# A four-layer metaformer on one core: paired units, skip additions on VectorE, and norms cut into steps between a MoE's units

**Trace summary.** The page is one execution under the profiler, slowest core; times in us unless marked ns, Lnnn a source line. Parts: engine busy times, 40 slices in busy tenths (PEclk is TensorE's granted clock), DMA queues, the critical chain, the costliest instruction groups (busy, mean ns, idle before and its releaser), DMA issues.

```text
span 500.4 us, 9065 instructions
## 1 busy us (share of the span) xinstructions
PE 371.1 (74%) x3258; PEld 194.8 (39%) x3258; DVE 422.6 (84%) x1512; ACT 210.6 (42%) x398; POOL 141.9 (28%) x127
## 2 busy tenths in 40 slices
PE   2848669947797656799997993880369969448996
PEld 1434423314236523356664662260133323114554
DVE  4788987598979988879999999888885497897997
ACT  1642024412401121478885883330034434217994
POOL 1720040040000000078885884011020003711552
PEclk9978779977887858799998997777579987559999
DMA  8700000000000000000000000000000000100000
GB/s 351 298 1 0 1 1 2 0 2 0 0 0 1 0 1 1 0 2 4 1 3 1 2 3 2 0 1 1 0 2 0 1 0 9 27 9 2 12 14 22
DMA packets 2860, 9.73 MB, mean 19 GB/s; under 512 B 512, under 2 KB 1152, under 8 KB 2688
## 3 DMA queue, kind: packets, MB, share of 16 engines
q1 hardware_dynamic: 1296, 5.21, 2.6%
q10 hardware_dynamic: 1008, 3.42, 1.7%
q0 software_dynamic: 512, 0.53, 0.5%
HBM read 8.63 MB, written 0.52 MB: 18 GB/s over the span
## 4 chain that ended last, share of the span: by engine, by line
DVE 32%; PE 17%; issue 7%; ACT 1%; DVEq 0%; ACTq 0%
DVE res L805 13%; PE bank L1232 3%; PE bank L1261 2%; DVE hx L1131 2%; PE bank L1196 2%; PE bank L1233 2%; DVE bst L616 2%; DVE rs L1116 1%; DVE rs L1130 1%; PE bank L1522 1%; PE bank L1520 1%; PE bank L1287 1%; DVE xt L601 1%; DVE kvx_mem L815 1%; DVE xn L632 1%
## 5 line engine op out<-in xcount | busy, mean ns | idle before, releaser
L1196 PE MATMUL bank<-xs 128*128 128x512 f16 x242 | 76.8, 486 | 61.0 <-DVE bst L616 56.0
L326 POOL TENSOR_TENSOR kvx_mem<-kvx_mem 128x512 f16<-128x512 f32 x64 | 74.0, 1159 | 120.7 <-ACT kvx_mem L459 120.7
L805 DVE SCALAR_TENSOR_TENSOR res<-bank,rp,res 128x64 f32<-128x64 f32 x384 | 83.4, 291 | 2.2
L1196 PEld LDWEIGHTS bank<-xs 128*128 128x128 f16 x242 | 28.1, 120 | 105.4 <-DVE bst L616 57.6
L1261 PE MATMUL bank<-w_high,kvx_mem 128*128 128x64 f16 x768 | 58.4, 194 | 2.3 <-POOL kvx_mem L326 1.7
L1261 PE MATMUL bank<-w_low,kvx_mem 128*128 128x64 f16 x768 | 58.1, 194 | 0.0
L1261 PEld LDWEIGHTS bank<-w_high,kvx_mem 128*128 128x128 f16 x768 | 50.8, 98 | 13.8 <-POOL kvx_mem L326 2.0
L1232 PE MATMUL bank<-xs,w_high 128*128 128x512 f16 x128 | 51.5, 402 | 4.6 <-DVE kvx_mem L815 4.6
L377 ACT ACTIVATE xt<-xn 128x256 f16<-128x256 f32 x32 | 11.6, 417 | 101.4 <-DVE xn L634 101.4
L1261 PEld LDWEIGHTS bank<-w_low,kvx_mem 128*128 128x128 f16 x768 | 49.0, 98 | 7.1 <-issue 0.3
L1233 PE MATMUL bank<-xs,w_low 128*128 128x512 f16 x128 | 51.3, 400 | 0.0
(11 more groups left out here) (310 smaller groups left out, 723.9 us busy)
## 6 DMA issues: line engine op xcount, KB each, us to landing
kvx_mem<-in_m SPq DMA_DIRECT2D x1, 2560.0 KB, 13.7
pack_l<-in_l ACTq DMA_DIRECT2D x1, 898.5 KB, 18.6
kvx_mem<-in_m SPq DMA_DIRECT2D x1, 768.0 KB, 18.5
pack_c<-in_c ACTq DMA_DIRECT2D x1, 648.0 KB, 5.7
pack_l<-in_l SPq DMA_DIRECT2D x1, 586.5 KB, 15.4
pack_x<-in_x SPq DMA_DIRECT2D x1, 512.0 KB, 5.5
pack_half<-in_half ACTq DMA_DIRECT2D x1, 512.0 KB, 7.7
pack_c<-in_c ACTq DMA_DIRECT2D x1, 512.0 KB, 14.0
```

The lines of the kernel that those rows point to most:

```text
L326: nc.gpsimd.tensor_tensor(gl[:, n % DEPTH, :], gw[:, n % DEPTH, :], gh[:, n % DEPTH, :], ALU.subtract).then_inc(S["unit_low_pool"], 1)
L805: last = V.scalar_tensor_tensor(res[:, x, :], bank[4 + j % 4][:, 64 * t:64 * t + 64], rp[:, x, e:e + 1], res[:, x, :], ALU.mult, ALU.add)
L1196: T.matmul(bank[unused][:, :], xs[:, 0:P], xs[:, 0:512], start=True, stop=True)
```

**Old kernel.**

| | us |
|---|---|
| median of 3 runs | 502.57 (501.96 to 503.05) |
| the profiled execution, its time | 502.17 |
| its span in the trace | 500.4 |
| DVE busy | 422.6 (84%), 1512 instructions |
| PE busy (matmul) | 371.1 (74%), 3258 instructions |
| ACT busy | 210.6 (42%), 398 instructions |
| POOL busy | 141.9 (28%), 127 instructions |

**Task.**

```
def reference(x, ...):
    x = x + L0_conv(ln_c(x))            # linear attention, gate, 1x1 conv
    t = t + L0_ffn(ln_t(t))             # MoE0
    x = x + L1_conv(ln_c(x))            # dilated local attention
    t = t + L1_ffn(ln_t(t))             # MoE1
    x = x + L2_conv(ln_c(x))            # hyper-connections, 3x3 conv
    t = t + L2_ffn(ln_t(t))             # MoE2
    x = x + L3_conv(ln_c(x))            # nearest of 256 codes
    t = t + L3_ffn(ln_t(t))             # MoE3
```

**Modification.** It has four parts.

1. **POOL.** The base additions are gone; the high-precision convolution weights and codes are now scaled and split when MoE0's routing is done (`b2_ready`). The borders of k and v are cleared by eight memsets of only the columns that a dilation reads, in the attention, once the first k and v have been taken (`kv1_out`). At the start POOL clears `cT` and `b2s`.
2. **DVE.** Four `add_skip` per turned MoE add `xn` to `res`, one chunk each, and the residual reads `res`. `early_norm` cuts the first half of the norms into 24 steps: 0 to 7 one `bn_stats` each, 8 to 10 mean and variance, 11 to 19 the reciprocal root, 20 and 21 subtract the mean, 22 and 23 multiply. They stand between the units. ACT makes the high parts of MoE1's first half at k = 59 and 61 in place of 67, DVE the low parts at k = 61 and 63 in place of 69.
3. **PE.** Turned units are issued in pairs. `spread` and the bias matmuls contract all 128 rows, with zeros in those that hold nothing. Two `keep_warm` stand in the dilated attention.
4. **DVE in the attention.** Two reductions become trees of additions.

```diff
@@ POOL @@
+            nc.gpsimd.memset(cT[:, :], 0.0).then_inc(S["consts_set"], 1)
+            nc.gpsimd.memset(b2s[:, :, :], 0.0).then_inc(S["consts_set"], 1)
...
-            with_skip(0)
+            pool.wait_ge(S["b2_ready"], 1)
             scale_weights(["convw", "cbT"])
             weight_lows(["convw", "cbT"])
 
-            pool.wait_ge(S["second_out"], chunks * units[0])
-            for x in (0, PADX + NT):
-                nc.gpsimd.memset(kvx[:, :, x:x + PADX, :, :].rearrange("p r x a c -> p r (x a c)"), 0.0)\
-                    .then_inc(S["pads_set"], 1)
+            pool.wait_ge(S["kv1_out"], 1)
+            for i, d in enumerate(DILS):
+                for x in (PADX - d, PADX + NT):
+                    nc.gpsimd.memset(kvx[:, :, x:x + d, :, 16 * i:16 * i + 16], 0.0).then_inc(S["pads_set"], 1)
             unit_lows(1)
...
-            with_skip(2)
@@ ACT @@
-                        if k >= 6 and (k - 6) % units[m] == 0:
-                            copy_out(m, (k - 6) // units[m])
+                        if k >= 7 and k % units[m] == 3:
+                            copy_out(m, k // units[m] - 1)
...
-                    if k == N + 3:
+                    if k == N - 5:
                         high(f"ln{2 * m + 2}", 0)
+                    if k == N - 3:
                         high(f"ln{2 * m + 2}", 1)
@@ DVE @@
+            def early_norm(step):
+                dve.wait_ge(S["vec_step"], steps[0])
+                t = slice(0, HALF)
+                a, b = bst[:, t, :], veps[:, t]
+                y, tmp, part = rstd[:, t], seed[:, t].bitcast(fp32), step_part[:, t]
+                if step < 8:
+                    last = V.bn_stats(bst[:, step, :], res[:, step, :])
+                elif step == 8:
+                    V.tensor_tensor(mean[:, t], a[:, :, 1], a[:, :, 4], ALU.add)
...
+                elif step == 11:
+                    last = V.tensor_scalar(seed[:, t], b.bitcast(i32), 1, None, ALU.arith_shift_right)
...
+                elif step < 22:
+                    x = slice(4 * (step - 20), 4 * (step - 20) + 4)
+                    last = V.tensor_tensor(xn[:, x, :], res[:, x, :], bc(mean[:, x], C), ALU.subtract)
+                else:
+                    x = slice(4 * (step - 22), 4 * (step - 22) + 4)
+                    V.tensor_tensor(xn[:, x, :], xn[:, x, :], bc(rstd[:, x], C), ALU.mult).then_inc(S["src_ready"], 1)
+                    return
+                steps[0] += 1
+                last.then_inc(S["vec_step"], 1)
...
+                def add_skip(c):
+                    t = slice(4 * c, 4 * c + 4)
+                    V.tensor_tensor(res[:, t, :], res[:, t, :], xn[:, t, :], ALU.add).then_inc(S["skip_added"], 1)
...
-                    if k in (8, 12):
-                        residual(k // 4 - 2)
-                    if k == 13:
-                        dve.wait_ge(S["acc_in"], SPREAD.index(m) * chunks + 2)
-                        stats(res, 0, 8, EPS_C)
-                rsqrt(rstd[:, 0:8], veps[:, 0:8], 8)
-                normed(res, 0, 8)
...
+                    if k == 7:
+                        residual(0)
+                        add_skip(3)
...
+                    if k == 11:
+                        residual(1)
...
+                    if k == 12:
                         dve.wait_ge(S["acc_in"], SPREAD.index(m) * chunks + 2)
+                        for step in range(4, 8):
+                            early_norm(step)
+                    if k > 12:
+                        for step in range(3 * k - 31, 3 * k - 28):
+                            early_norm(step)
+                for step in range(17, 24):
+                    early_norm(step)
                 residual(2)
...
-                    if k == LAG + 2 * U + 1:
-                        dve.wait_ge(S["out_added"], added_before(m) + 2 * U + 2)
-                        stats(res, 0, 8, EPS_C)
-                    if k == N:
-                        rsqrt(rstd[:, 0:8], veps[:, 0:8], 8)
-                        normed(res, 0, 8)
-                    if k == N + LAG:
+                    if LAG + U <= k < LAG + U + 4:
...
+                        early_norm(k - LAG - U)
+                    if LAG + 2 * U <= k < LAG + 2 * U + 20:
...
+                        early_norm(k - LAG - 2 * U + 4)
+                    if k == LAG + 2 * U + 24:
...
                         low(f"ln{2 * m + 2}", 0)
+                    if k == LAG + 2 * U + 26:
                         low(f"ln{2 * m + 2}", 1)
...
-                    seq(V.tensor_reduce(ls[:, :].rearrange("p (i g) -> p i g", i=4),
-                                        le[:, :, :, :].rearrange("p i t g -> p i g t"), AX, ALU.add))
+                    part = tops_mem[:, :].rearrange("p (i s g) -> p i s g", i=4, s=3)
+                    sums = ls[:, :].rearrange("p (i g) -> p i g", i=4)
+                    seq(V.tensor_tensor(part, le[:, :, 0:3, :], le[:, :, 3:6, :], ALU.add))
+                    seq(V.tensor_tensor(part, part, le[:, :, 6:9, :], ALU.add))
+                    seq(V.tensor_tensor(sums, part[:, :, 0, :], part[:, :, 1, :], ALU.add))
+                    seq(V.tensor_tensor(sums, sums, part[:, :, 2, :], ALU.add))
...
-            seq(V.tensor_reduce(stk[:, :, 48:64], pool_prod[:, :].rearrange("p (t x c) -> p x c t", t=9, c=16), AX,
-                                ALU.add))
+            row3 = pool_prod[:, 0:768]
+            seq(V.tensor_tensor(row3, row3, pool_prod[:, 768:1536], ALU.add))
+            seq(V.tensor_tensor(row3, row3, pool_prod[:, 1536:2304], ALU.add))
+            seq(V.tensor_tensor(row3[:, 0:256], row3[:, 0:256], row3[:, 256:512], ALU.add))
...
@@ PE @@
-                    T.matmul(bank[4 + k % 2][:, :], sel[:, P * un:P * un + P], cT[0:2 * E, 512 * c:512 * c + 512],
+                    T.matmul(bank[4 + k % 2][:, :], K["sel0_rows"][:, P * un:P * un + P], cT[:, 512 * c:512 * c + 512],
...
+                    for k in range(0, N + 2, 2):
+                        if early_units <= k + 2 < N:
+                            first(k + 2)
+                            first(k + 3)
                         if k < N:
                             spread(k)
+                            spread(k + 1)
+                        if k >= 6 and k % U == 2:
+                            turn_back(k // U - 1)
+                        if k >= 2:
+                            turned_second(k - 2)
+                            turned_second(k - 1)
...
+            keep_warm(8, unused=5)
             pe.wait_ge(S["kv1_in"], 8)
...
+            keep_warm(10, unused=3)
             pe.wait_ge(S["logit_product"], 4)
```

More of the change, by code:

```diff
@@ L103, in metaformer @@
             K[name] = packs["half"][0:rows, at:at + cols]
+        at, _, cols = where["sel0"]
+        K["sel0_rows"] = packs["half"][0:P, at:at + cols]
         WH, WL = {}, {}
@@ L196, in metaformer @@
         c2 = sb("c2", [P, NT, 32], fp16)
[L197 to L198 removed]
+        cT = sb("cT", [P, NT * P], fp16)
+        b2s = sb("b2s", [P, 2, 64], fp16)
         DEPTH = 8
[L203 removed]
+        HIGH_LAG, LAG, PLAIN_LAG = 2, 5, 3
         ring = DEPTH * 512
@@ L780, in turned_units @@
                         .then_inc(S["weighted"], 1)
[L781 to L789 removed]
+                    if k == 1:
+                        add_skip(0)
+                    if k == 3:
+                        add_skip(1)
+                    if k == 5:
+                        add_skip(2)
+                    if k == 7:
+                        residual(0)
+                        add_skip(3)
+                    if m == 0 and k == 4:
+                        mix_weights()
+                    if m == 0 and k == 6:
+                        projection_weights()
+                    if m == 0 and k == 8:
+                        last_bias()
+                    if m == 0 and k == 9:
+                        phi_sums()
+                    if k == 11:
+                        residual(1)
+                    if k == 8:
+                        dve.wait_ge(S["acc_in"], SPREAD.index(m) * chunks + 1)
+                        for step in range(4):
+                            early_norm(step)
+                    if k == 12:
+                        dve.wait_ge(S["acc_in"], SPREAD.index(m) * chunks + 2)
+                        for step in range(4, 8):
[4 more added lines that the diff above has]
+                for step in range(17, 24):
+                    early_norm(step)
                 residual(2)
+                dve.wait_ge(S["src_ready"], chunks * SPL.index(f"ln{2 * m + 2}") + 2)
                 low(f"ln{2 * m + 2}", 0)
@@ L1333, in moe @@
                 if m in SPREAD:
-                    for k in range(N + TURNED_LAG):
-                        if early_units <= k + ahead < N:
-                            first(k + ahead)
+                    pe.wait_ge(S["consts_set"], 5)
+                    for k in range(0, N + 2, 2):
+                        if early_units <= k + 2 < N:
+                            first(k + 2)
```

(8 more changed lines are left out.)

56 lines of the change are left out of this document (39 added, 17 removed).

**After the run.** Change in run time: -4.4%.

The changed kernel takes 479.97 us (median of 4 runs, 479.55 to 483.25) against 502.81 for the kernel before in the same comparison: ratio 0.9558, interval 0.951 to 0.9605. The forecast was 480.2 within 476.5 to 488.5. The profiled execution has a span of 477.6, 22.8 less than before.

A forecast was written before the change was run, and what follows sets the result against it. DVE was taken to bound MoE1 and PE MoE0's units; savings of 3.8 + 2.1 + 4.9 + 5.6 + 1.4 + 4.5 = 22.3 us from 502.17 gave 479.9 profiled, 480.2 as a median, range 476.5 to 488.5.

The forecast's parts named there:

- A: MoE0's norm: four low halves fall from 5.24 to 1.43 us without POOL's base addition beside them; 3.8 us saved.
- D: Turned units of MoE0 and MoE2: pairing saves 2.3 us per MoE; with moved norm steps 2.8 each, 5.6 for both.
- E: Dilated attention: last reduction as additions saves 1.1 us, warming before the logit sum 0.3; together 1.4 (0.5 to 2.0).
- F: MoE1: norm work moved into the loop removes 10.55 us and adds 6.0, including 1.0 of waits; net 4.5 saved.
- B: MoE2's norm: four low halves that took 3.58 us beside POOL's base addition get faster; 2.1 us saved.
- C: Between MoE0 and the attention: moving POOL's two memsets frees a small DVE instruction of 5.05 us; 4.9 us saved.
- Rival 1: MoE1: POOL's subtractions hold up DVE's steps, 8.9 us of waits in place of 1.0; time 488.1; chance 0.21.
- Rival 2: Attention: the logit sum speeds up with the clock, so DVE's 2.60 us wait vanishes; time 477.9; chance 0.06.
- Rival 3: Turned units: pairing gains nothing, leaving 0.5 us per MoE; time 484.8; chance 0.08.
- Rival 4: MoE1: in lock-step, each of 23 operations waits a whole POOL subtraction, 1.16 us; time 505.9, slower; chance 0.02.

The follow-up runs named there:

- the three small edits: Changed kernel with 128-row code-norm matmuls in the search, MoE1's second low half one unit earlier, 9 warming matmuls for 12 in MoE2's routing: 478.27 us.

**Why the prediction was right or wrong.**

The total is right to 0.2 us, and that is partly luck: A, D and E gave 1.5 more than forecast and the routings 2.2 that the sum did not have, while F gave 1.0 less and the search took 1.8 back. Terms A, B and C came as priced, and the reasons for A and B are shown by their run.

- **Term C's size was right, its reason half.** The 4.9 go with the memsets, but the steps alone would have done it too, by taking the last TENSOR_SCALAR out of the memsets' way, with 0.23 us to spare. The prediction put it down to the memsets alone.
- **Term D's sum was near (5.6; 6.3 without the memset), its split wrong.** The step that failed is giving pairing 2.3 per MoE and the moved steps the other 0.5, and adding the two. Pairs alone brought 1.7, but on top of the steps 0.2 in MoE0 and 0.9 in MoE2; steps alone brought 1.0 to 1.4, and on top of the pairs nothing: they stand in for each other. The 128 rows, 1.1 per MoE, were entered at nothing. Of the 0.30 per unit that the prediction took for changes that pairing halves, 0.10 is the late start of a 16-row spread (0.31 for 0.21), which the zero rows take away without pairs too.
- **Term E was low by 0.6 in this trace**, 2.0 for 1.4; by the other traces, 21.5 to 22.5 from the third maximum on, it is 1.1 to 2.1. The reduction gave its 1.1 (the rows show it; no run undoes the trees). The wait of 0.54 for PE in front of it went too, and the denominators' tree, priced at 0, became worth 0.3 (1.83 for 2.14 up to the reciprocal). That wait hangs on the clock of the value sum: its matmuls come 9 in 4.00 us at a granted clock of 0.50 and 20 at 1.00 in the changed kernel's windows (0.43 and 0.21 apart), and there the clock rose earlier. The 0.3 for warming the logit sum did not come: the step that failed is that warming moves the sum's start, for which PE waits on DVE. That the sum does not follow the clock did hold: its matmuls stand 0.69 apart at either level, and in the run with MoE1's norm at its old places, at 1.00 throughout, it takes 11.28 us. The rule on spacing in "TensorE: Matmul & The Clock Gate" of the Trainium skill, section "Wait — 56ns, not 53.3ns?", N / 1.2 GHz cold and about N / 2.4 GHz warm, would have 256 columns 0.21 and 0.11 apart, by an estimate from it. The value sum shows its ratio at twice that spacing, the logit sum does not even show the ratio; what spaces the latter was not tried.
- **Term F was too large by 1.0.** In the loop the change costs 0.7 (first to last product 89.81 before, 90.51 after), less than the forecast's 1.45 (6.0 less 4.55), also because the second low half comes behind the last product. The end, from the last product to the second half, went from 11.41 to 7.19, 4.2 and not 6.0. The step that failed is that only a second layer and four additions follow POOL's last low part: 20 additions stood in line behind the second low half, which waited 0.76 for POOL. The 1.0 us for waits was really 1.9 here and 0.8 in the run with the norm at its old places in the turned units, whose step 9 met no subtraction (stretch 96.56). Rival 1 describes the mechanism, but two of the 18 places met it, where it had a mean of 0.49 at each.
- **What the sum did not have** are -0.6 and -1.6 in the two routings and +1.8 in the search, -0.4 together. They go with the granted clock. MoE0's routing began at 0.50 before and was at 1.00 after. MoE2's had 0.50 to 0.65 in its first 8 us before and 1.00 after, and is 10.2 to 10.5 or 11.5 to 11.6 in traces of kernels that do not differ there; the search with one-row matmuls is 35.3 to 38.2, the longer the earlier the clock falls.
- Rival 2 fell (2.50 left of 2.60). Rival 3 was half right: pairing gained, but on top of the steps only 0.2 and 0.9. Rival 4 did not occur.

**What to carry to other kernels.**

Ask of each gain whether another part of the same change would bring it alone: in MoE0, undoing the steps or the memsets alone showed nothing, and undoing both cost 4.8 us. Where rows show a gap at a matmul of few rows between full ones, it is worth trying to pad it with zeros (1.1 us per MoE here). And where an instruction lasts several times its like, look up what POOL runs beside it before pricing the instruction.

**What was not expected of the hardware.**

Padding a matmul's contraction with zeros changed its neighbours' times: a 16-row spread behind a 128-row matmul started 0.31 us later, a 128-row one 0.21. In the search for the codes PE was busy without a break with matmuls of which half had one row, and the granted clock stayed at 0.50; with 128 rows in all, the same stretch ran at 1.00 (windows above). Two traces show it, the second that of the three small edits:

```profile
396.50:399.50 3.00, 3.00 (x30) 1.00 0.05 10
```

In all twelve other traces the clock is at 0.50 before PE is done with the search. Two memsets on POOL held a TENSOR_SCALAR for 5.05 us and let TENSOR_TENSORs of two SBUF inputs pass at 0.76 for two.
